# Expert gate and up computed transposed, and the maxima rows issued by SyncE

**Profile.** One profiled execution on the slowest core, in us unless ns is written; L12 is line 12 of the kernel. 1 busy time (PEld: TensorE's weight loads), 2 busy tenths in 40 slices (PEclk: granted clock), 3 DMA queues, 4 the chain that ended last, 5 costly groups with the idle time before them and its releaser, 6 DMA issues. The chain is left out here.

```text
span 905.0 us, 15922 instructions
## 1 busy us (share of the span) xinstructions
PE 770.1 (85%) x5759; PEld 359.2 (40%) x5759; DVE 593.8 (66%) x1201; ACT 514.6 (57%) x1132; POOL 171.4 (19%) x262
## 2 busy tenths in 40 slices
PE   1899999979744899998775999999999999999553
PEld 0555555544322577764331223323233323332421
DVE  4456666652456233374999788989888879990386
ACT  1544444325432444463330788888788868889364
POOL 4012222220017701505441001101010101001010
PEclk9999999999955799997785899999999989999858
DMA  9600000000021331201322110111101010000001
GB/s 310 206 1 1 1 1 1 2 0 1 0 88 47 126 96 34 73 25 41 120 96 92 80 36 36 55 45 45 55 36 57 35 67 24 2 2 2 0 1 46
DMA packets 32262, 44.99 MB, mean 50 GB/s; under 512 B 3514, under 2 KB 26682, under 8 KB 30474
## 3 DMA queue, kind: packets, MB, share of 16 engines
q1 hardware_dynamic: 29482, 37.75, 12.1%
q0 software_dynamic: 2560, 4.41, 1.8%
q10 hardware_dynamic: 144, 1.81, 0.6%
HBM read 31.43 MB, written 12.32 MB: 48 GB/s over the span
## 5 line engine op out<-in xcount | busy, mean ns | idle before, releaser
L1893 DVE TENSOR_REDUCE sa_NM<-ps 128x1 f32<-128x1024 f32 x256 | 300.8, 1215 | 43.5 <-PE ps L1767 41.2
L1853 ACT ACTIVATE sa_arena<-ps 128x512 f32<-128x512 f32 x512 | 270.6, 599 | 57.0 <-PE ps L1785 54.9
L1785 PE MATMUL ps<-sa_QS,sa_KS 75*32 75x512 bf16 x2048 | 162.1, 393 | 11.1 <-DMA sa_QS<-sa_MT 8.7
L1796 PE MATMUL ps<-sa_arena 128*32 128x512 f32 x1024 | 135.7, 606 | 0.3 <-ACT sa_arena L1853 0.2
L1766 PE MATMUL ps<-sa_KS,sa_QS 64*128 64x512 bf16 x256 | 94.7, 412 | 14.2 <-DVE sa_NM L1893 12.4
L1767 PE MATMUL ps<-sa_KH,sa_QH 64*128 64x512 bf16 x256 | 94.7, 412 | 0.0
L1785 PEld LDWEIGHTS ps<-sa_QS,sa_KS 75*32 75x32 bf16 x2048 | 44.3, 96 | 116.8 <-ACT sa_arena L1853 65.8
L1307 DVE TENSOR_TENSOR ex_h<-ex_sg,ps 128x352 f32<-128x352 f32 x46 | 23.8, 518 | 67.0 <-ACT ex_sg L1175 62.5
L1766 PEld LDWEIGHTS ps<-sa_KS,sa_QS 64*128 64x128 bf16 x256 | 21.7, 94 | 109.2 <-DVE sa_NM L1893 54.7
L344 PE MATMUL ps<-WA,ATT 128*128 128x128 f32 x48 | 15.4, 435 | 38.9 <-ACT ATT L300 31.2
L1712 POOL CAST sa_MP<-sa_NM 128x16 bf16<-128x16 f32 x16 | 3.1, 196 | 239.0 <-DVE sa_NM L1893 239.0
(11 more groups left out here) (291 smaller groups left out, 1265.0 us busy)
## 6 DMA issues: line engine op xcount, KB each, us to landing
sa_QS<-parts_q SPq DMA_DIRECT2D x21, 192.0 KB
sa_KS<-parts_k SPq DMA_DIRECT2D x21, 192.0 KB
sorted_x<-zeros SPq DMA_DIRECT2D x2, 1472.0 KB, 11.2
sorted_y<-ex_ys SPq DMA_DIRECT2D x46, 64.0 KB
WE<-pack_b SPq DMA_DIRECT2D x2, 1408.0 KB, 8.3
sa_QH<-parts_q SPq DMA_DIRECT2D x14, 192.0 KB
WC<-pack_c SPq DMA_DIRECT2D x1, 1924.5 KB, 7.4
WA<-pack_a ACTq DMA_DIRECT2D x1, 1766.0 KB, 7.2
```

What stands on the lines that cost most here:

```text
L1785: ins = pe.matmul(ps[32 * c:32 * (c + 1), bank(n), :], KS[0:KR, g % NQ, kc // 4, h, k:k + 32], QS[0:KR, g % NQ, u % 2, h, :], start=True, ...
L1796: ins = pe.matmul(ps[32 * h:32 * (h + 1), PV, :], VG[:, (u // 2) % 2, kc, h, :], PR[:, kc % 2, h, :], start=(kc == 0), stop=(kc == KC - 1) ...
L1853: act.activation(PR[:, kc % 2, h, :], ps[:, bank(n), :], ACT.Exp, scale=SCALE).then_inc(ring_used, 1)
L1893: dve.tensor_reduce(NM[:, v % 2, x:x + 1], ps[:, 2 * (t % 2):2 * (t % 2) + 2, :].rearrange("p b n -> p (b n)"), AX.X, ALU.max, negate=True ...
```

**Old kernel.**

| what | before |
|---|---|
| median of 3 runs | 899.71 us (897.36 to 901.36) |
| the profiled execution | 907.04 us, span 905.0 us |
| PE busy | 770.1 us (85%) |
| VectorE busy | 593.8 us (66%) |
| ScalarE busy | 514.6 us (57%) |
| GpSimd busy | 171.4 us (19%) |

**Computes.**

```python
# experts: B*S = 2048 tokens, H = 128, I = 352, E = 8 experts, TOP_K = 2
logits = xf @ router_w.T
top_vals, top_idx = jax.lax.top_k(logits, TOP_K)
top_w = jax.nn.softmax(top_vals, axis=-1)
...
h = jax.nn.silu(g) * u            # g, u = x Wg.T, x Wu.T of the token's expert
y = jnp.einsum('eti,ehi->eth', h, Wd)
...
# second attention: b = 2, s = 1024, 16 heads of 8
attn = jnp.einsum('bhqd,bhkd->bhqk', query, key) / scale
attn = jax.nn.softmax(attn, axis=-1)
out = jnp.einsum('bhqk,bhkd->bhqd', attn, value)
```

**Patch.** Experts: ScalarE copies the gate and up weights of a tile's expert (128 x 704) to a buffer wt, two tiles ahead, and loads the expert's number into a register of its own for that. TensorE takes blocks of wt as the stationary operand and streams x transposed (128 columns) through them, three blocks for gate and three for up, so that gate and up come out transposed; SiLU and the product then work on 384 columns and write hT directly. The three transposes of h on TensorE and ScalarE's copy of them are gone, and the banks set free double-buffer x transposed and the result.

Second attention: SyncE issues the maxima rows of each unit instead of GpSimd, in one sequence with the stacks: maxima rows of an even unit, then the stack of a later group, maxima rows of the odd unit, then its half stacks. GpSimd keeps the split and the division.

```diff
@@ -1011 +1011 @@
-        xT, sg, h, hT = sb("xT", [P, 2, P]), sb("sg", [P, 2, I]), sb("h", [P, 2, IP]), sb("hT", [P, 2, 3, P])
+        xT, sg, hT = sb("xT", [P, 2, P]), sb("sg", [P, 2, IP]), sb("hT", [P, 2, IP])
+        wt = sb("wt", [P, 2, 2 * I])
...
-        XB, YB = 6, 7
+        XB, YB = 4, 6
@@ -1079,32 +1080,29 @@
                 def turn_x(n):
                     b, k = at(n)
                     pe.wait_ge(xs_in[0 if k < G[1] else 1], 16 * (b + 1))
-                    wait(pe, xt_out, n)
-                    pe.transpose(ps[:, XB, 0:P], xs[:, b, k, :], ident).then_inc(xt_ready, 1)
+                    wait(pe, xt_out, n - 1)
+                    pe.transpose(ps[:, XB + n % 2, 0:P], xs[:, b, k, :], ident).then_inc(xt_ready, 1)
 
                 def gate_up(n):
                     wait(pe, xt_out, n + 1)
                     wait(pe, silu_ready, n - 1)
                     wait(pe, h_ready, n - 1)
-                    e = bass.ds(expert[n], 1)
-                    pe.matmul(ps[:, n % 2, 0:I], xT[:, n % 2, :], WE[:, e, 0:I].rearrange("p o i -> p (o i)"), start=True, stop=True)
-                    pe.matmul(ps[:, 2 + n % 2, 0:I], xT[:, n % 2, :], WE[:, e, I:2 * I].rearrange("p o i -> p (o i)"),
-                              start=True, stop=True).then_inc(gu_ready, 1)
-
-                def turn_h(n):
+                    wait(pe, wt_ready, n + 1)
+                    for k in range(2):
+                        for m in range(3):
+                            r = min(P, I - P * m)
+                            ins = pe.matmul(ps[0:r, 2 * k + n % 2, P * m:P * (m + 1)],
+                                            wt[:, n % 2, I * k + P * m:I * k + P * m + r], xT[:, n % 2, :],
+                                            start=True, stop=True)
+                    ins.then_inc(gu_ready, 1)
+
+                def down(n):
                     wait(pe, h_ready, n + 1)
-                    wait(pe, ht_out, n - 1)
-                    for m in range(3):
-                        ins = pe.transpose(ps[:, 4 + n % 2, P * m:P * (m + 1)], h[:, n % 2, P * m:P * (m + 1)], ident)
-                    ins.then_inc(ht_ready, 1)
-
-                def down(n):
-                    wait(pe, ht_out, n + 1)
-                    wait(pe, y_out, n)
+                    wait(pe, y_out, n - 1)
                     e = bass.ds(expert[n], 1)
                     for m in range(3):
                         r = min(P, I - P * m)
-                        ins = pe.matmul(ps[:, YB, 0:P], hT[0:r, n % 2, m, :],
+                        ins = pe.matmul(ps[:, YB + n % 2, 0:P], hT[0:r, n % 2, P * m:P * (m + 1)],
                                         WE[0:r, e, 2 * I + D * m:2 * I + D * (m + 1)].rearrange("p o i -> p (o i)"),
                                         start=(m == 0), stop=(m == 2))
                     ins.then_inc(y_psum, 1)
@@ -1129,7 +1127,6 @@
                         turn_x(n + 2)
                     if n + 1 < N:
                         gate_up(n + 1)
-                    turn_h(n)
                     if n:
                         down(n - 1)
                 down(N - 1)
@@ -1167,27 +1164,32 @@
                 def x_out(n):
                     act.wait_ge(xt_ready, n + 1)
                     wait(act, gu_ready, n - 1)
-                    act.activation(xT[:, n % 2, :], ps[:, XB, 0:P], ACT.Copy).then_inc(xt_out, 1)
+                    act.activation(xT[:, n % 2, :], ps[:, XB + n % 2, 0:P], ACT.Copy).then_inc(xt_out, 1)
 
                 def silu(n):
                     act.wait_ge(gu_ready, n + 1)
                     wait(act, h_ready, n - 1)
-                    act.activation(sg[:, n % 2, :], ps[:, n % 2, 0:I], ACT.Silu).then_inc(silu_ready, 1)
-
-                def h_out(n):
-                    act.wait_ge(ht_ready, n + 1)
-                    wait(act, y_psum, n - 1)
-                    act.activation(hT[:, n % 2, :, :].rearrange("p m k -> p (m k)"), ps[:, 4 + n % 2, 0:IP], ACT.Copy).then_inc(ht_out, 1)
-
+                    act.activation(sg[:, n % 2, :], ps[:, n % 2, 0:IP], ACT.Silu).then_inc(silu_ready, 1)
+
+                def weights_of(n):
+                    b, k = at(n)
+                    if k == 0:
+                        act.wait_ge(ranked, NR * b + OWNERS)
+                    e = bass.ds(act.value_load(OWN[0:1, b, k:k + 1], min_val=0, max_val=E - 1), 1)
+                    wait(act, gu_ready, n - 1)
+                    act.activation(wt[:, n % 2, :], WE[:, e, 0:2 * I].rearrange("p o i -> p (o i)"), ACT.Copy).then_inc(wt_ready, 1)
+
+                weights_of(0)
+                weights_of(1)
                 x_out(0)
                 x_out(1)
                 silu(0)
                 for n in range(N):
                     if n + 2 < N:
                         x_out(n + 2)
+                        weights_of(n + 2)
                     if n + 1 < N:
                         silu(n + 1)
-                    h_out(n)
                     if n == NT + 15:
                         n1.deviation_y(act, 0)
                         n1.deviation_y(act, 1)
@@ -1303,13 +1304,13 @@
                 def hidden(n):
                     dve.wait_ge(silu_ready, n + 1)
                     dve.wait_ge(gu_ready, n + 1)
-                    wait(dve, ht_ready, n - 1)
-                    dve.tensor_tensor(h[:, n % 2, 0:I], sg[:, n % 2, :], ps[:, 2 + n % 2, 0:I], ALU.mult).then_inc(h_ready, 1)
+                    wait(dve, y_psum, n - 1)
+                    dve.tensor_tensor(hT[:, n % 2, :], sg[:, n % 2, :], ps[:, 2 + n % 2, 0:IP], ALU.mult).then_inc(h_ready, 1)
 
                 def result(n):
                     b, k = at(n)
                     dve.wait_ge(y_psum, n + 1)
-                    dve.tensor_copy(ys[:, b, k, :], ps[:, YB, 0:P]).then_inc(y_out, 1)
+                    dve.tensor_copy(ys[:, b, k, :], ps[:, YB + n % 2, 0:P]).then_inc(y_out, 1)
 
                 hidden(0)
                 for n in range(N):
@@ -1685,13 +1686,23 @@
                 stack(sp, 1)
                 stack_halves(sp, 1)
                 parts_landed(sp)
-                stack(sp, 2)
-                for g in range(2, NG):
-                    sp.wait_ge(s_ready, 2 * NS * (g - 1))
-                    if g >= NQ:
-                        sp.wait_ge(ring_ready, place["key", 2 * (g - NQ) + 1, 31] + 1)
+
+                def maxima_in(v):
+
+                    sp.wait_ge(ring_used, place["maxima", v] + 1)
+                    sp.dma_start(QS[MR:KR, (v // 2) % NQ, v % 2, :, :].rearrange("i h n -> i (h n)"),
+                                 MT[:, v % 2, :]).then_inc(rows_in[v % 2], 16)
+
+                for v in range(NU):
+                    maxima_in(v)
+                    g = v // 2 + 2
+                    if g < NG and v % 2 == 0:
+                        if g >= NQ:
+                            sp.wait_ge(ring_ready, place["key", 2 * (g - NQ) + 1, 31] + 1)
                         stack(sp, g)
-                    stack_halves(sp, g)
+                    if g < NG and v % 2:
+                        sp.wait_ge(s_ready, 2 * NS * (g - 1))
+                        stack_halves(sp, g)
 
             @block.gpsimd
             def _(pool):
@@ -1717,12 +1728,6 @@
                     pool.wait_ge(mp_ready, 4 * v + 3)
                     pool.tensor_tensor(p3, MD[:, :], p2, ALU.subtract).then_inc(mp_ready, 1)
 
-                def maxima_in(v):
-
-                    pool.wait_ge(ring_used, place["maxima", v] + 1)
-                    pool.dma_start(QS[MR:KR, (v // 2) % NQ, v % 2, :, :].rearrange("i h n -> i (h n)"),
-                                   MT[:, v % 2, :]).then_inc(rows_in[v % 2], 16)
-
                 def divide(u):
 
                     pool.wait_ge(rd_ready, u + 1)
@@ -1738,7 +1743,6 @@
                 values(1)
                 for v in range(NU):
                     split_maxima(v)
-                    maxima_in(v)
                     if v >= 2:
                         divide(v - 2)
                     if v >= 2 and v % 2 == 0 and v // 2 + 1 < NG:
```

More of the change, by code:

```diff
@@ L1019, in experts @@
         scattered, xs_in = ([sem("ex_%s%d" % (n, b)) for b in range(2)] for n in ("scattered", "xs_in"))
-        xt_ready, xt_out, gu_ready, silu_ready, h_ready, ht_ready, ht_out, y_psum, y_out = (
-            sem("ex_" + n) for n in "xt_ready xt_out gu_ready silu_ready h_ready ht_ready ht_out y_psum y_out".split())
+        xt_ready, xt_out, gu_ready, silu_ready, h_ready, y_psum, y_out, wt_ready = (
+            sem("ex_" + n) for n in "xt_ready xt_out gu_ready silu_ready h_ready y_psum y_out wt_ready".split())
         ONE_HOT, TOTALS, OFFSETS, ROUNDED, BEGINS, ENDS, PAST, OWNERS, PLACES, NR = 1, 2, 3, 4, 5, 6, 7, 8, 9, 9
@@ L1054, in rank @@
                     small = 2 * P + 64 * b
-                    pe.wait_ge(made, 6)
+                    pe.wait_ge(made, 5)
                     pe.wait_ge(ranked, r + ONE_HOT)
@@ L1202, in _ @@
                 pool.memset(full[:, :], 1.0).then_inc(made, 1)
```

(5 more changed lines are left out.)

**After the run.** The kernel now needs 0.63% less time.

The kernel after takes 895.28 us (median of nine runs, 892.48 to 897.43), beside 901.25 us of before in as many (897.36 to 904.01): a ratio of 0.9937, 95% interval 0.9914 to 0.996. It is some 6 us faster, where 13 us had been forecast. Its profiled execution took 896.81 us.

What follows compares the result with a forecast made beforehand. TensorE was taken to bound the kernel in both changed stages; 8 us from the experts plus 5 us from the attention made 13 us, from 899.7 to 887 us, with 8 chances in 10 of 876 to 903 us.

Steps and rivals of the forecast that it cites:

- The experts, 8 us forecast: Experts, TensorE: without the turns of h a tile takes 2.12 us, 0.17 us less; 46 tiles give about 8 us.
- The feared way to a slower kernel: Experts: register load holds ScalarE 1.2 us a tile, 46 tiles add 19 us, time about 914 us; slower 0.17.
- The attention, 5 us forecast: Second attention: rows go out ahead of the stacks, saving 5 us of TensorE's 8.7 us of waits for maxima rows.
- its queue no longer standing before the rows: Second attention: GpSimd's queue no longer precedes the maxima rows; counted within the 5 us, with no size of its own.

**Why the prediction was right in one part and wrong in the other.**

The main cause of the measured outcome: the experts give the 8 us that were forecast for them, and the attention's part gives next to nothing, because the first unit's maxima rows, now issued by SyncE, stand in its queue behind the stacks of the next group and hold TensorE up for 11.1 us, where they had held it up for 0.46 us. That eats what the waits of the later units, now gone, give back (8.2 us in the trace of before).

- **The experts, 8 us forecast: right.** The forecast took the price of a 128-column product with fresh weights from the down products (three in 0.67 us) and found 2.12 us a tile instead of 2.29 us. The trace has 2.11 us, and the 46 tiles take 106.6 us from the first turn of x to the last down, 8.0 us less. With this part alone the kernel took 894.98 us beside 900.43 us of before (ratio 0.9928, interval 0.9883 to 0.9973), about the 895.28 us of the whole change. The medians differ by 5.5 us; the interval, 2 to 11 us, holds the 8.
- **The feared way to a slower kernel did not come.** The forecast's strongest rival was a register load that holds ScalarE for 1.2 us in each tile. The load leaves 0.33 us a tile open, which does not make ScalarE the slower engine; with the new copy of 0.79 us its work is 1.88 us a tile, beside TensorE's 2.11 us. It limits only three tiles beside which ScalarE also computes for the next norm (4.0 us of waits).
- **The attention, 5 us forecast: wrong, and this is the step that failed.** The forecast said that the rows now go out ahead of the stacks, so that the two no longer collide. That holds from unit 1 on: there the six waits of before (8.2 us) are gone, though SyncE issues these rows too, so SyncE as issuer is not what held the first. It does not hold for unit 0. SyncE issues the stack and half stacks of group 1 from 472.8 to 481.4 us, before the loop that orders the rest; the first rows follow at 486.25 us and the key scores begin at 502.78 us. The 5 us are thus the term that was wrong. The forecast counted what order the loop gives and did not ask what was in the queue when it began. With the attention's part alone the kernel took 900.83 us beside 900.43 us (ratio 0.9981, interval 0.9945 to 1.0016): by the medians nothing in place of the 5 us, by the interval between 5 us less and 1.4 us more.
- **The cause was shown.** With only unit 0's rows issued by GpSimd, on another queue, and the same stacks on their way, the 11.1 us fell to 0.26 us, and the time from 895.28 to 891.49 us (ratio to before 0.9847, interval 0.9787 to 0.9907, beside 0.9937). It fell by less than the wait because the second unit's rows then met the next stack in SyncE's queue and held TensorE up for 3.24 us, with a lower clock behind it. With all rows issued by GpSimd and the stacks held back until the rows had landed, no wait is left but 1.4 us, and the kernel took 888.57 us (ratio 0.9833, interval 0.9785 to 0.9881), 12 us less than before. That kernel does what the forecast took the change to do, rows ahead of stacks in every unit, and it comes near the 887 us. So GpSimd as issuer had not been the trouble either, though the forecast also counted on its queue no longer standing before the rows.
- **The odd units.** The trace of before bears out the collision for the rest: past unit 0 all its waits lie in odd units, up to unit 11, whose rows were issued amid or right behind the half stacks; the even units, and units 13 and 15, for which no stack is loaded, never waited, though GpSimd issued their rows in the same way. The rows landed 5.3 us after their issue in unit 1 and 5.8 us in unit 11, but 2.2 us in units 2 and 12.
- **What stays open.** The exact share of the attention in the 6 us. Its parts, 8 us saved and 10.6 us lost, are as large as the 7 us between two executions of the same attention; in the two traces that differ so, the granted clock averages 0.97 and 0.99 over some 340 us, which is worth as much.

**What to carry to other kernels.**

Moving a small urgent transfer to another engine's queue puts it behind all that this queue still holds, not only behind what the new order shows: list the issues before the first one too, with their bytes and the rate at which they drain. Keep transfers that TensorE waits for on a queue without bulk loads, or issue the bulk after them, with a wait where needed. And count waits per unit, not in total: seven short ones and one long one have nearly the same sum.

**What the runs showed of the hardware.**

**One queue is served in order, two share the engines.** 12 KB of rows behind a backlog of one queue needed 16.5 us from issue to use; on another queue, with the same backlog next to them, 5.5 to 5.7 us (5.3 to 5.5 us from issue to landing); with no stacks under way the landing took 2.2 us. The Trainium skill, "DMA: Bandwidth & Descriptors", section "Queues, rings and completion order", says that each DMA engine takes turns between the queues that have work for it and consumes a queue's descriptors in ring order. The traces agree with both: on SyncE's queue the packets of the rows ran at 498.1 us and from 501.8 to 502.0 us, 25 to 29 us behind the issue of the first stack, about as long as the backlog needs to drain; on GpSimd's queue they ran 4.0 to 4.4 us after the issue (485.14 us), each in the place of one of the stacks' three.

**The stacks drain slowly, at some 79 GB/s.** A stretch of the kernel after in which little but stacks moves (same columns as above; the last three are granted clock, DMA share and GB/s):

```profile
496.00:503.00 7.00, 0.22 (x4) 0.17 (x8) 0.00 (x0) 0.00 (x0) 0.00 (x0) 0.50 0.19 77
503.00:508.00 5.00, 5.00 (x40) 1.22 (x36) 2.22 (x2) 3.79 (x8) 0.00 (x0) 0.50 0.19 79
508.00:513.00 5.00, 5.00 (x44) 1.06 (x36) 2.62 (x4) 2.89 (x6) 0.00 (x0) 0.74 0.19 79
```

A share of 0.19 of 16 engines is three engines' worth. At this rate the 1.97 MB of group 1's stack and half stacks (six of 192 KB, two of 192, one of 128, two of 96, one of 64 KB) need 25 us by estimate, and 472.8 + 25 = 498 us lies near the 498 to 502 us at which the rows' packets ran. The same page of the Trainium skill, section "Why a DMA increments its semaphore by 16 and not by 1", says that a DMA uses the largest number of engines, up to 16, that divides the slowest dimension of both its sides; with 3 copies on the one side and 24 partitions on the other that would be 3. The share of 0.19 agrees; no run here changed the shape of the stacks.

**Short waits can cost clock as well.** In the profiled execution of before, TensorE's wait of 1.75 us that ended at 649.8 us was followed by a granted clock of 0.67 from 650 to 655 us, that of 2.0 us in unit 11 by 0.71 and 0.61 from 735 to 745 us. With the experts' part alone the odd units waited 0.8 to 1.3 us, and the clock stayed at 1.00. The wait of 11.1 us of after cannot be charged so. The clock was at 0.50, the lower level of 1.2 GHz, from 475 us on, before that wait began, and behind it from 502.8 to 510.5 us; but in before, with a wait of only 0.46 us at the same place, it was 0.50 as well from 475 to 496 us and from 496.5 to 504.5 us.
